# Hiding the self-and-above score tiles in TensorE's accumulation instead of on VectorE and GpSimd

### What is the reference?

```python
def _rel_shift(x):
    B, H, S, L = x.shape
    x = jnp.pad(x, ((0, 0), (0, 0), (0, 0), (1, 0)))
    x = x.reshape(B, H, L + 1, S)
    return x[:, :, 1:S + 1, :]
...
term1 = jnp.einsum('bhqd,bhkd->bhqk', Q, K)
term2 = jnp.einsum('bhqd,kd->bhqk', Q, r)
term3 = jnp.einsum('hd,bhkd->bhk', u, K)[:, :, None, :]
term4 = jnp.einsum('hd,kd->hk', v, r)[None, :, None, :]
scores = (term1 + term3 + _rel_shift(term2 + term4)) / jnp.sqrt(jnp.asarray(dk, dtype=x.dtype))
attn = jax.nn.softmax(scores, axis=-1)
out = jnp.einsum('bhqk,bhkd->bqhd', attn, V).reshape(B, S, H * dv)
```

### What was edited?

In an upper unit, both kinds, a fifth matmul now adds a 128x512 mask (identity times `up_kq` or `up_qk`) to the bank. VectorE takes the four maxima with one `tensor_reduce` in place of four `tensor_tensor_reduce`. GpSimd's `hide_upper` and the semaphore `s_up` are gone. In this stage unit 8's products with the values move from slot 14 to slot 10, and the last group from slot 20 (slot 2 of the next round) to slot 19; ScalarE's `take_out` moves from slot 3 to slot 2.

```diff
@@ def lag(rd)
     if rd.s == REL:
-        return {6: [0, 1, 2, 3, 4], 10: [5, 6, 7], 14: [8, 9, 10, 11, 12], 20: [13, 14, 15, 16, 17]}
+        return {6: [0, 1, 2, 3, 4], 10: [5, 6, 7, 8], 14: [9, 10, 11, 12], 19: [13, 14, 15, 16, 17]}
@@ buffers (the constants are loaded once, and s_up goes)
-        up_seen = sb("up_seen", [P, P], BF16)
+        up_qk = sb("up_qk", [P, HALF], BF16)
+        up_kq = sb("up_kq", [P, HALF], BF16)
@@ unit_kq, upper units
                         for i, (kt, qt, _, at) in enumerate(unit):
-                            mm = pe.matmul(bank[:, at * P:(at + 1) * P], keys[rows, slot, kt * P:(kt + 1) * P],
-                                           qst_up[rows, slot, qt * P:(qt + 1) * P], start=i == 0, stop=i == len(unit) - 1)
+                            pe.matmul(bank[:, at * P:(at + 1) * P], keys[rows, slot, kt * P:(kt + 1) * P],
+                                      qst_up[rows, slot, qt * P:(qt + 1) * P], start=i == 0, stop=False)
+                        mm = pe.matmul(bank[:, :], identb[:, :], up_kq[:, :], start=False, stop=True)
@@ unit_qk, upper units
                         for i, (qt, kt, _, at) in enumerate(unit):
-                            mm = pe.matmul(bank[:, at * P:(at + 1) * P], qst_up[rows, slot, qt * P:(qt + 1) * P],
-                                           keys[rows, slot, kt * P:(kt + 1) * P], start=i == 0, stop=i == len(unit) - 1)
+                            pe.matmul(bank[:, at * P:(at + 1) * P], qst_up[rows, slot, qt * P:(qt + 1) * P],
+                                      keys[rows, slot, kt * P:(kt + 1) * P], start=i == 0, stop=False)
+                        mm = pe.matmul(bank[:, :], identb[:, :], up_qk[:, :], start=False, stop=True)
@@ take_values
-                if rd.s == REL and upper(rd.kq[u]):
-                    pe.wait_ge(s_up, 2 * (n - REL * HEADS) + (2 if final else 1))
@@ ScalarE's program
-                    if u == (3 if stage(rd.n - 1) == REL else 2) and rd.n > 0 and stage(rd.n - 1) != RBF:
+                    if u == 2 and rd.n > 0 and stage(rd.n - 1) != RBF:
                         take_out(rd.n - 1)
@@ maxima, upper units
-                    dve.wait_ge(s_sm, item - 2)
-                    for qt, _, _, at in unit:
-                        to = 2 * NT + qt
-                        ins = dve.tensor_tensor_reduce(seen[:, item % 3, at * P:(at + 1) * P], bank[:, at * P:(at + 1) * P], up_seen[:, :],
-                                                       1.0, 3.0 * BIG, ALU.add, ALU.max, mx[:, slot, to:to + 1])
-                    ins.then_inc(s_sm, 1)
+                    to = 2 * NT + unit[0][0]
+                    dve.tensor_reduce(mx[:, slot, to:to + 4], bank[:, :].rearrange("p (t q) -> p t q", t=4), AX.X, ALU.max)\
+                        .then_inc(s_sm, 1)
@@ GpSimd's program
-            def hide_upper(n, u):
-
-                pool.wait_ge(s_exp, ROUNDS[n].exps + u + 1)
-                tile = probs_of(n, u).rearrange("p (t q) -> p t q", t=4)
-                pool.affine_select(tile, tile, [[0, 4], [-1, P]], ALU.is_ge, 0.0, base=-2, channel_multiplier=1).then_inc(s_up, 1)
...
-                    if u == 0 and rd.n > 0 and stage(rd.n - 1) == REL:
-                        hide_upper(rd.n - 1, 17)
-                    if u == 9 and rd.n >= 0 and rd.s == REL:
-                        hide_upper(rd.n, 8)
@@ constants
-        "up_seen": hide(i[None, :] < i[:, None] + 2),
+        "up_qk": np.tile(hide(i[None, :] < i[:, None] + 2), (1, 4)),
+        "up_kq": np.tile(hide(i[:, None] < i[None, :] + 2), (1, 4)),
```

More of the change, by code:

```diff
@@ L473, in build @@
         s_mp = sem("s_mp")
-        s_up = sem("s_up")
         s_zc = sem("s_zc")
@@ L730, in _ @@
             const1(heads_of[:, :], k["heads_of"])
-            for dst, n in ((low_seen, "low_seen"), (low_kq, "low_kq"), (up_seen, "up_seen")):
+            for dst, n in ((low_seen, "low_seen"), (low_kq, "low_kq"), (up_qk, "up_qk"), (up_kq, "up_kq")):
                 const1(dst[:, :], k[n].bitcast(BF16))
```

### What does the profiler show before the change?

How to read it: one execution, slowest core, us unless ns; L and a number is a source line. 1 busy time by engine, 2 the same in 40 slices (tenths; PEclk the granted TensorE clock), 3 DMA queues, 4 the chain that set the end, 5 groups by cost and what they waited for, 6 DMA issues and landing times.

```text
span 2886.0 us, 107108 instructions
## 1 busy us (share of the span) xinstructions
PE 2688.2 (93%) x43744; PEld 1600.5 (55%) x43744; DVE 2082.1 (72%) x5639; ACT 2112.9 (73%) x3765; POOL 829.2 (29%) x1493
## 2 busy tenths in 40 slices
PE   4999999999999999999999999899999999899995
PEld 2666665655555555666666566566644444444443
DVE  3888888631312228888788888878789989899893
ACT  1777776789999986666666666556678878788784
POOL 3212223240303233612631451251133140241101
PEclk9999999999999999999999999999999999999997
DMA  6324242343323342412321231231123232232211
GB/s 172 100 82 117 81 116 82 111 137 92 116 84 118 109 136 68 123 49 56 114 69 49 85 115 49 70 91 56 43 70 92 68 90 62 76 97 62 78 54 32
DMA packets 197778, 250.62 MB, mean 87 GB/s; under 512 B 48340, under 2 KB 113748, under 8 KB 197288
## 3 DMA queue, kind: packets, MB, share of 16 engines
q1 hardware_dynamic: 197288, 243.77, 28.8%
HBM read 133.28 MB, written 100.14 MB: 81 GB/s over the span
## 4 chain that ended last, share of the span: by engine, by line
PE 66%; DVE 21%; issue 6%; ACT 3%; SPq 2%; DMA 1%; POOL 1%; DVEq 0%; ACTq 0%; POOLq 0%
PE ppv L949 28%; DVE mx L1206 14%; PE ring L808 6%; PE ring L856 6%; PE ring L793 5%; PE ring L889 3%; PE ring L819 3%; PE pm L980 2%; DVE seen L1190 2%; ACT probs L1084 1%; DVE seen L1201 1%; PE ring L905 1%; PE pm L1033 1%; PE pm L1024 1%; ACT xn L1092 1%
## 5 line engine op out<-in xcount | busy, mean ns | idle before, releaser
L1084 ACT ACTIVATE probs<-ring 128x512 f32<-128x512 f32 (+1 forms) x3280 | 1979.8, 701 | 702.2 <-PE ring L808 320.7
L1206 DVE TENSOR_REDUCE mx<-ring 128x1 f32<-128x512 f32 (+2 forms) x2112 | 1287.6, 650 | 250.0 <-PE ring L856 92.1
L949 PE MATMUL ppv<-probs,values 128*32 128x128 f32 x30208 | 1158.3, 278 | 8.5 <-POOL probs L1460 3.0
L949 PEld LDWEIGHTS ppv<-probs,values 128*32 128x32 f32 x30208 | 792.3, 110 | 324.6 <-issue 170.2
L1201 DVE CUSTOM_DVE_ANT_0 seen<-ring,low_seen 128x512 f32<-128x512 f32 x576 | 392.6, 682 | 73.4 <-PE ring L856 73.0
L863 PE MATMUL ring<-kst,qst 48*128 48x512 bf16 (+1 forms) x1060 | 365.7, 391 | 40.8 <-DVE mx L1206 20.7
L819 PE MATMUL ring<-qst,kst 51*128 51x512 bf16 (+2 forms) x1092 | 345.2, 385 | 3.1 <-ACT probs L1084 2.5
L1430 POOL CAST mparts<-mall 128x8 bf16<-128x8 f32 x192 | 36.6, 191 | 891.9 <-DVE mall L1224 597.4
L856 PE MATMUL ring<-kst,qst 112*128 112x512 bf16 (+3 forms) x768 | 251.7, 328 | 11.8 <-DVE mx L1190 7.8
L808 PE MATMUL ring<-qst,kst 115*128 115x512 bf16 (+3 forms) x768 | 251.1, 327 | 0.0
L1460 POOL TENSOR_SCALAR_AFFINE_SELECT probs<-probs 128x512 f32<-128x512 f32 x128 | 81.3, 635 | 571.3 <-ACT probs L1084 352.7
(11 more groups left out here) (140 smaller groups left out, 2964.0 us busy)
## 6 DMA issues: line engine op xcount, KB each, us to landing
qst<-records_q SPq DMA_DIRECT2D x448, 96.0 KB
heads_out<-osb SPq DMA_DIRECT2D x256, 128.0 KB, 2.0
kst<-records_k SPq DMA_DIRECT2D x320, 96.0 KB
records_k<-parts SPq DMA_DIRECT2D x96, 256.0 KB, 3.3
records_q<-parts SPq DMA_DIRECT2D x96, 256.0 KB, 3.4
kst<-records_k SPq DMA_DIRECT2D x128, 102.0 KB
oT<-heads_out SPq DMA_DIRECT2D x64, 128.0 KB, 2.7
den<-inverses SPq DMA_DIRECT2D x48, 128.0 KB, 2.6
```

What stands on the lines that cost most here:

```text
L949: mm = pe.matmul(ppv[32 * g:32 * g + 32, c:c + P], values[:, (n // H) % 2, v:v + 32], src[:, at * P:(at + 1) * P], start=u == 0 and qt < 4 ...
L1084: nc.scalar.activation(probs_of(rd.n, u), src, ACT.Exp, scale=1.0 if rd.s == RBF else SCALE).then_inc(s_exp, 1)
L1206: ins = dve.tensor_reduce(mx[:, slot, to:to + 1], bank[:, at * P:(at + nt) * P], AX.X, ALU.max)
```

### What were the times without the change?

| What | Value |
|---|---|
| time, median of 3 runs | 2889.84 us (2887.76 to 2889.88) |
| time of the profiled execution | 2887.76 us |
| span in the profile | 2886.0 us |
| PE (TensorE matmul) busy | 2688.2 us, 93% |
| DVE (VectorE) busy | 2082.1 us, 72% |
| ACT (ScalarE) busy | 2112.9 us, 73% |
| POOL (GpSimd) busy | 829.2 us, 29% |
| relative stage, first to last L1190 | 1074.7 to 2067.0 us |
| L1190 VectorE, 128x128, x512 | 117.5 us, 286 ns each |
| L1206 VectorE, mostly 128x512, x2112 | 1287.6 us, 650 ns each |
| L1460 GpSimd `affine_select`, 128x512, x128 | 81.3 us, 635 ns each |

### Did it help?

Slower: a run takes 1.0% more time than it did.

| | before | after |
|---|---|---|
| time, median | 2889.86 us (4 runs) | 2918.39 us (4 runs) |
| ratio, with its 95% interval | | 1.0102 (1.0085 to 1.0119) |
| span in the profile | 2886.0 us | 2913.2 us |
| TensorE busy | 2688.2 us | 2717.3 us |
| VectorE busy | 2082.1 us | 2061.4 us |

What follows compares the result with a forecast made beforehand. The prediction took TensorE to bound the relative stage. From 2890 us it added 55 us for mask matmuls, took back 40 us of waits for VectorE and put the new slots at zero: 2905 us, range 2876 to 2932 us.

Steps and rivals of the forecast that it cites:

- The limit: Relative stage, about 1000 of 2886 us: TensorE bounds it, busy 195 of each 200 us, against 166 for VectorE.
- The price of the masks, +55 us: TensorE, upper units of the relative stage: 256 added full-width mask matmuls of 0.22 us each add 55 us.
- What comes back, -40 us: TensorE's waits for VectorE, 35 and 19 us, 54 us together: most close, and 40 us are taken back.
- the new slots of the products: Unit 8 and last group, one slot sooner after their exponential: short ScalarE waits against a little given back, put at zero.
- VectorE's saving, 38 us: VectorE at upper units: one full-width reduce for four pieces frees some 0.3 us a unit, 38 us in all.
- GpSimd off the path: Relative stage: GpSimd works 82 of 200 us, so losing its 128 selects does not change the time.
- The way to a faster kernel: Upper units: lighter VectorE returns all 54 us plus 15 us from other waits, giving 2876 us; faster by over 0.2%: 0.27.

### Why was the prediction right in its direction, and where its sum was off?

The forecast was 15 us slower, 2905 us, and 28.5 us slower was measured, 2918.4 us: the direction was right, the size nearly twice the forecast one, and inside the stated range of 2876 to 2932 us.

**The limit: right.** The prediction held that TensorE bounds this stage. With VectorE relieved by 21 us and GpSimd by 77 us over it, the relative stage still grew from 1024 to 1054 us, with TensorE 97% busy before and after.

**The cause of the loss is the 256 added mask matmuls on TensorE.** Put alone into the kernel before, with VectorE and GpSimd doing all that they did, they took it from 2889.4 to 2920.4 us, which is more than the loss of the whole change (28.5 us).

**The price of the masks, +55 us: right.** (The prediction's 256 matmuls of 0.22 us make 56 us and not 55.) Issuing each mask twice in the changed kernel added 55.3 us, 0.216 us for each of 256. The profile gave this as the distance between starts (0.22 us), while the duration in the records is 0.38 us; 256 of those would have been 97 us. The page "TensorE: Matmul & The Clock Gate" of the Trainium skill, section "Back-to-back issue gap", gives N / 2.4 + 2.5 ns as the gap of an isolated matmul at the high clock, which is 216 ns for 512 columns; the 0.216 us measured here agree with it. The same section has about 131 ns as the sustained spacing of 512-column matmuls, each with its weight load. The runs here measured 216 ns for such pairs, and the measurement decides.

**What comes back, -40 us: the term that was mis-sized.** Measured, 55.3 - 28.5 = 27 us came back. That most of the waits for VectorE would close was right: 38.8 of 46.3 us of them did. What they were worth was wrong, in three ways.

First, the pool of waits was counted too large. The prediction added up 35 and 19 us of idle time before one line, 54 us. That view sums the idle time of weight loads and of matmuls, and the two sit idle together: in the kernel before, 27.0 us of the 34.8 us behind the upper unit's reduction were weight loads, and 7.8 us the matmuls of partly the same waits. Counted once, the waits behind all of VectorE's reductions at that line were 46.3 us.

Second, a closed microsecond of that count returned less than one. The masks alone closed 31.7 us and returned 24 us; the single reduce alone closed 21.2 us and returned 16.4 us; the whole change closed 38.8 us and returned 27 us. The least was returned with the mask and the reduce on the maxima's side only, 15.6 us for 31.3 us closed, and the trace of that kernel lost 5 us more than the kernel before to a lower granted clock. A part of the gap shows in the trace: the weight load's idle time begins before the next matmul could have started. At one wait in the kernel before, the weight load had been idle for 1.20 us, and its matmul came 1.08 us later than it would have without the wait. If 0.12 us are too much in each of the 57 waits behind the upper unit's reduction, that is 7 of their 27.0 us, an estimate from one wait.

Third, the new slots of the products, which the prediction put at zero, probably took some of it away again, as said below.

The two means by which the waits closed, VectorE's shorter work and TensorE's later arrival, are two cures for the same wait. The single reduce alone, which leaves the hiding out of those maxima, made the kernel 16.4 us faster (2873.0 us), and the masks alone swallowed 24 us of their own price. Both together returned 25 to 29 us in three kernels, and not the sum of 40. With the masks in place the single reduce made no difference by the times (2920.4 and 2920.5 us) and 4 us by the stage in the profiles: with the masks alone the waits behind the upper unit's reduction had already gone from 27.0 to 7.1 us, while VectorE executed the same instructions as before.

**VectorE's saving, 38 us: too large.** It was 30 us of busy time (844.9 to 815.1 us with the reduce alone), 0.23 us a unit where 0.3 was taken. The prediction's own rows allow it: 0.93 us for the four pieces less 0.69 us for a reduce. It mattered little for the sum, because with the masks in place VectorE was hardly waited for.

**GpSimd off the path: right but for one wait.** With its 128 selects put back beside the masks and the single reduce, the ratio to the kernel before was 1.0101, and 1.0098 without them; by the medians it is 4.5 us. The trace of the kernel before has one wait of TensorE behind a select, of 3.0 us, which the change took away.

**The new slots of the products at zero: probably too low.** With the old slots put back the changed kernel took 2916.0 us against 2918.4 us, inside the intervals. But the relative stage took 1053.8 us in the profile with the new slots and 1047.6 us with the old ones, at the same loss to the clock, and one small transpose waits for VectorE 54 times instead of 12, for 14.3 us instead of 5.5. This speaks for a cost of about 6 us, which one trace of each kernel does not prove.

**The way to a faster kernel did not open**, since it needed more waits than there were: 27 us came back, where more than 55 us would have been needed. What was taken from VectorE alone was worth 16.4 us.

**A remainder: luck with the clock.** In the profiles the relative stage lost about 6.8 us to stretches at a lower granted clock before the change and 3.4 us after it, and the rest of the execution took 2.7 us less after it. So about 6 of the 27 us may be no closed waits. Whether the change itself spared the stage a drop of the clock was not tested.

### What carries over to other kernels?

Moving work from an engine with slack to the engine that bounds the stage has the bounding engine's price, and the relief on the other side pays back at most what the bounding engine was waiting for it: here 256 matmuls of 0.216 us against waits that returned 27 us. Added work on the waiting engine and less work on the engine that it waits for close the same wait, so their gains must not be added (24 and 16 us singly, 25 to 29 us together); what shortened VectorE without adding to TensorE (the single reduce, with the hiding left out of the computation) made the kernel 16 us faster. Size a pool of waits from one kind of record, and expect less than all of it back. Where two kernels differ by a few microseconds, compare the stage that was changed, and the granted clock within it, before reading the difference of the whole times.

### What did the runs show of the hardware?

An added full-width bf16 matmul with a 128x128 weight load of its own cost 0.216 us in a stream that was 97 to 98% busy; that is the price of the pair, with the weight load (97 ns in the records) overlapped. At a granted clock of 0.50 the matmul after a full-width one started 0.43 us after it, where at 1.00 it was 0.22 us (the kernel before, at 1851.43 and at 1699.26 us). One `tensor_reduce` of 128x512 into four maxima lasted 685 to 692 ns in the records, where four masked 128x128 reductions lasted 286 ns each and started 0.21 us apart: the instructions of VectorE overlap, so the four in place of the one cost 0.23 us of busy time and not the 0.46 us that the sum of durations suggests. The page "VectorE: DVE Perf Modes" of the Trainium skill, section "The TRN2 errata — SBUF-src ops pay a fixed extra latency per instruction", has 120 cycles and one for each element at 0.96 GHz for a source in PSUM, an estimate of 658 ns for 512 elements and 258 ns for 128; both lie some 30 ns under the records.
